# Dense experts: token weights broadcast through DRAM instead of by matmuls, and three gate buffers

**Profiler page.** The page is one execution under the profiler, slowest core; times in us unless marked ns, Lnnn a source line. Parts: engine busy times, 40 slices in busy tenths (PEclk is TensorE's granted clock), DMA queues, the critical chain, the costliest instruction groups (busy, mean ns, idle before and its releaser), DMA issues. The chain is left out here.

```text
span 3672.9 us, 67588 instructions
## 1 busy us (share of the span) xinstructions
PE 2435.5 (66%) x18068; PEld 1504.3 (41%) x18076; DVE 2013.5 (55%) x4737; ACT 1270.0 (35%) x2448; POOL 1778.4 (48%) x1719
## 2 busy tenths in 40 slices
PE   2555558968888869999999754344213342299990
PEld 1333336746666623333333222122112332289980
DVE  2222222338888846666666558887866887011114
ACT  0111113326666524444444255555531110022220
POOL 6777750013333323333333156666633777577772
PEclk9777779979999979999999876666555555555565
DMA  1111100011000030000000011221110000244445
GB/s 28 24 25 25 25 18 17 21 33 30 4 0 0 1 132 0 0 0 0 0 0 0 5 57 57 80 80 58 57 69 9 26 26 25 67 127 127 127 119 138
DMA packets 195166, 150.32 MB, mean 41 GB/s; under 512 B 123143, under 2 KB 167205, under 8 KB 189955
## 3 DMA queue, kind: packets, MB, share of 16 engines
q1 hardware_dynamic: 117868, 90.86, 8.2%
q0 software_dynamic: 30720, 29.62, 3.2%
q10 hardware_dynamic: 46487, 28.82, 2.8%
HBM read 104.63 MB, written 46.73 MB: 41 GB/s over the span
## 5 line engine op out<-in xcount | busy, mean ns | idle before, releaser
L168 POOL DMA_INDIRECT gath<-in_emb,rows_now x384 | 395.6, 1030 | 128.5 <-issue 128.5
L2284 POOL DMA_INDIRECT ys_dram<-y,to x320 | 314.6, 983 | 128.6 <-issue 93.7
L1020 POOL TENSOR_TENSOR hid<-up,wide 126x512 f32<-126x512 f32 (+1 forms) x96 | 121.4, 1265 | 482.2 <-PE ps_d L1293 452.7
L1196 ACT ACTIVATE gate<-ps_g 128x512 f32<-128x512 f32 (+2 forms) x352 | 210.2, 597 | 380.4 <-PE ps_u L1265 288.6
L1950 POOL DMA_INDIRECT xs_dram<-rows,slot_now x256 | 266.3, 1040 | 114.7 <-issue 113.8
L1265 PE MATMUL ps_u<-xw,w 64*128 64x512 f32 x512 | 282.5, 642 | 0.0
L1264 PE MATMUL ps_g<-flt,w 64*128 64x512 f32 x512 | 282.2, 641 | 0.0
L1129 DVE TENSOR_TENSOR hid<-ps_u,gate 128x512 f32<-128x512 f32 x256 | 173.2, 686 | 163.0 <-ACT gate L1196 134.0
L2267 DVE COPY y<-ps_y 128x256 f32<-128x256 f32 x80 | 34.0, 424 | 255.5 <-PE ps_y L2316 254.9
L293 PE MATMUL ps_t<-ident,ys 128*128 128x128 f32 x64 | 17.4, 427 | 234.7 <-DVE ys L244 234.7
L1293 PE MATMUL ps_d<-hid,w 128*64 128x512 f32 x512 | 171.9, 617 | 0.0
(11 more groups left out here) (397 smaller groups left out, 6976.2 us busy)
## 6 DMA issues: line engine op xcount, KB each, us to landing
Bb<-bc_dram SPq DMA_DIRECT2D x16, 1024.0 KB, 4.7
Cb<-bc_dram SPq DMA_DIRECT2D x16, 1024.0 KB, 6.5
w<-in_moe_w ACTq DMA_DIRECT2D x160, 96.0 KB
w<-in_moe_w SPq DMA_DIRECT2D x160, 96.0 KB
xs_dram<-pad SPq DMA_DIRECT2D x8, 1320.0 KB, 13.9
x<-xs_dram SPq DMA_DIRECT2D x80, 132.0 KB
bc_dram<-bc ACTq DMA_DIRECT2D x32, 256.0 KB, 2.0
got<-ys_dram SPq DMA_DIRECT2D x16, 512.0 KB, 5.3
```

The source lines that it names most:

```text
L168: pool.indirect_dma_start(gath[:, b, n, t, :], None, a[f"emb{n + 2}"], bass.IndirectOffsetOnAxis(ap=rows_now[:, b, n, t:t + 1], axis=0), b ...
L1020: pool.tensor_tensor(hid[r, j], up[r, j], wide_s[r, j], ALU.mult).then_inc(s["hid_p"], 1)
L1196: act.activation(gate[r, j % 4], ps_g[r, (j + b) % 2], ACT.Silu).then_inc(s["gated"], 1)
L2284: pool.indirect_dma_start(ys.rearrange("p t d -> (p t) d"), bass.IndirectOffsetOnAxis(ap=to[:, b, t:t + 1], axis=0), y[:, b, t, :], None, ...
```

**Timings so far.**

- time, median of 3 runs: 3676.5 us (3674.95 to 3678.1)
- the profiled execution: 3674.67 us, span 3672.9 us
- mean granted TensorE clock: 0.761 of full speed
- busy in the span: PE 66%, PE weight load 41%, DVE 55%, ACT 35%, POOL 48%
- first and last up matmul of the stage (L1265): 1334.8 and 2071.6 us
- the `ps_w` matmuls (L1276, L1278): 128 of 384 ns and 96 of 395 ns, medians
- transfers that repeat through the stage's blocks: none: 0 GB/s in 1500 to 1593 us

**Reference program.**

```python
flat = _rmsnorm(x, ln2_w).reshape(-1, Cx)                  # [16384, 64]
probs = softmax(flat @ router_w.T)                         # 8 experts
tp, ti = top_k(probs, 2); tp = tp / (sum(tp) + 1e-09)
weights = sum(tp[..., None] * one_hot(ti, 8), axis=1)      # [16384, 8]
for e in range(8):
    hh = silu(flat @ w1[e].T) * (flat @ w3[e].T)           # 170 wide
    out = out + weights[:, e:e + 1] * (hh @ w2[e].T)
```

**Modification.** The weights are kept in float32 and transposed as they are (8 rows). SyncE stores each block's 8 x 512 weights to DRAM, waits for the store, and loads them back broadcast over partitions: two transfers of 512 KB for the four `xw` tiles (`wide_x`) and eight of 84 KB for the three hidden tiles (`wide_r`). The seven matmuls into `ps_w`, ScalarE's three copies out of it and the split into three parts go. The freed PSUM bank becomes a third buffer of `ps_g`. The transpose of the next block's weights moves from chunk 9 to chunk 8, and the first two `xw` products move from chunks 0 and 1 to chunks 1 and 2. SyncE's writing of the padding now stands behind the loads of the last block.

```diff
...
+    wexp = nc.dram_tensor("wexp", (NE, TILES * P), F32).ap()
     with ExitStack() as c:
...
-        wtt = sb("wtt", [24, 2, W], BF16)
+        wtt = sb("wtt", [NE, 2, W])
+        wide_x = sb("wide_x5", [P, 4, W])
         xw = sb("xw5", [P, 4, W])
...
         up = sb("up5", [P, MIXED, W])
-        wide_s = sb("wide5", [P, MIXED, W])
+        wide_r = sb("wide_r5", [P, MIXED, W])
         hid = sb("hid5", [P, SL, W])
...
         pad = sb("pad5", [P, PAD, ROW])
-        ps_g = kit.ps(c, "ps_g5", [P, 2, W])
+        ps_g = kit.ps(c, "ps_g5", [P, 3, W])
         ps_u = kit.ps(c, "ps_u5", [P, 3, W])
-        ps_w = kit.ps(c, "ps_w5", [P, W])
         ps_d = kit.ps(c, "ps_d5", [P, W])
...
         names = ("w_in ready sq_ready var_ready fl_ready flt_done flt_out router lg_out gap_ready th_ready w_ready wtt_done wtt_out "
-                 "ups gated upped wide wide_out xw_ready hid_p down od_out o_done acc_ready out pad_ready padded").split()
+                 "ups gated upped w_stored x_spread r_spread xw_ready hid_p down od_out o_done acc_ready out pad_ready padded").split()
         s = {n: sem(n + "_5") for n in names}
...
+            for dst, src in ((ident[:], a["ident"]), (wr[:], a["moe0_wr"]), (ln2[:], a["ffn_ln2"])):
                 sp.dma_start(dst, src).then_inc(s["w_in"], 16)
...
                 sp.dma_start(dst, src).then_inc(s["w_in"], 16)
+
+            def spread(i, b, later=True):
+
+                here = bass.ds(i * W, W)
+                kit.hold(sp, s["wtt_out"], i + 1)
+                sp.dma_start(wexp[:, here], wtt[:, b]).then_inc(s["w_stored"], 16)
+                kit.hold(sp, s["w_stored"], i * 16 + 16)
+                if later:
+
+                    kit.hold(sp, s["xw_ready"], i * 4)
+                for odd in range(2):
+                    got = wexp.rearrange("(k two) w -> two k w", two=2)[odd:odd + 1, :, here]
+                    sp.dma_start(wide_x[64 - 64 * odd:P - 64 * odd], got.to_broadcast([64, 4, W])).then_inc(s["x_spread"], 16)
+                if later:
+
+                    kit.hold(sp, s["hid_p"], i * MIXED)
+                for j in range(3):
+                    experts = range(j, NE, 3)
+                    for m, e in enumerate(experts):
+                        sp.dma_start(wide_r[REST * j:REST * j + REST, m], wexp[e:e + 1, here].to_broadcast([REST, W])).then_inc(s["r_spread"], 16)
+
+            spread(0, 0, later=False)
+            with sp.Fori(0, BLOCKS // 2 - 1) as i:
+                spread(i * 2 + 1, 1)
+                spread(i * 2 + 2, 0)
+            spread(BLOCKS - 1, 1)
             sp.wait_ge(s["pad_ready"], 1)
...
                 kit.hold(pool, s["upped"], i * CH + j + 3)
-                kit.hold(pool, s["wide_out"], i * MIXED + j + 1)
+                if j == 0:
+                    kit.hold(pool, s["r_spread"], i * (16 * NE) + 16 * NE)
                 kit.hold(pool, s["down"], spent(j, i))
-                pool.tensor_tensor(hid[r, j], up[r, j], wide_s[r, j], ALU.mult).then_inc(s["hid_p"], 1)
+                pool.tensor_tensor(hid[r, j], up[r, j], wide_r[r, j], ALU.mult).then_inc(s["hid_p"], 1)
...
             dve.sem_inc(s["down"], PAIRS + 1)
-            dve.sem_inc(s["xw_ready"], 1)
             dve.sem_inc(s["od_out"], 1)
...
-            for odd in range(2):
-                dve.tensor_copy(spread[:, :, 64 - 64 * odd:128 - 64 * odd], by_expert[:, odd::2, 0:64])
-            dve.tensor_copy(spreadr[:], by_expert[:, :, P:HID])
             dve.tensor_copy(iota[:], iotai[:]).then_inc(s["ready"], 1)
...
                 dve.drain()
-                dve.tensor_tensor(wt[:], hot[:, 0], hot[:, 1], ALU.add)
-                dve.drain()
-                dve.tensor_copy(wb[:, 0], wt[:])
-                dve.drain()
-
-            def parts(n):
-
-                dve.tensor_copy(w3[:, :, 0], wb[:, 0])
-                dve.tensor_tensor(rest[:], wt[:], wb[:, 0], ALU.subtract)
-                dve.drain()
-                dve.tensor_copy(wb[:, 1], rest[:])
-                dve.drain()
-                dve.tensor_copy(w3[:, :, 1], wb[:, 1])
-                dve.tensor_tensor(w3[:, :, 2], rest[:], wb[:, 1], ALU.subtract).then_inc(s["w_ready"], 1)
+                dve.tensor_tensor(wt[:], hot[:, 0], hot[:, 1], ALU.add).then_inc(s["w_ready"], 1)
...
-                kit.hold(dve, s["wide"], i * len(SHARED) + SHARED.index(f"x{k}") + 1)
-                dve.tensor_tensor(xw[:, k], ps_w[:], flt[:, b], ALU.mult).then_inc(s["xw_ready"], 1)
+                if k == 0:
+                    kit.hold(dve, s["x_spread"], i * 32 + 32)
+                dve.tensor_tensor(xw[:, k], wide_x[:, k], flt[:, b], ALU.mult).then_inc(s["xw_ready"], 1)
...
                 for j in range(CH):
-                    if j in (0, 1, 4, 6):
-                        weighted(i, (0, 1, 4, 6).index(j), b)
+                    if j in (1, 2, 4, 6):
+                        weighted(i, (1, 2, 4, 6).index(j), b)
                     hidden(i, j, b)
...
                     if after:
-                        {3: ranked, 4: powers, 5: shares, 6: weights, 7: parts}.get(j, lambda n: None)(i + 1)
+                        {3: ranked, 4: powers, 5: shares, 6: weights}.get(j, lambda n: None)(i + 1)
...
             variance(1)
-            for piece in (ranked, powers, shares, weights, parts):
+            for piece in (ranked, powers, shares, weights):
                 piece(0)
...
                 kit.hold(act, s["wtt_done"], n + 1)
-                act.activation(wtt[:, b], ps_r[0:24, :], ACT.Copy).then_inc(s["wtt_out"], 1)
+                act.activation(wtt[:, b], ps_r[0:NE, :], ACT.Copy).then_inc(s["wtt_out"], 1)
...
-                    act.activation(gate[r, j % 4], ps_g[r, (j + b) % 2], ACT.Silu).then_inc(s["gated"], 1)
-                    if j in (2, 3, 5):
-                        m = (2, 3, 5).index(j)
-                        rm = slice(0, size[m])
-                        kit.hold(act, s["wide"], i * len(SHARED) + SHARED.index(f"r{m}") + 1)
-                        act.activation(wide_s[rm, m], ps_w[rm], ACT.Copy).then_inc(s["wide_out"], 1)
+                    act.activation(gate[r, j % 4], ps_g[r, j % 3], ACT.Silu).then_inc(s["gated"], 1)
                     if before and j == 3:
...
                             curve(i + 1)
-                        if j == 9:
+                        if j == 8:
                             turned(i + 1, 1 - b)
...
                 for t in range(T):
-                    mm = pe.transpose(ps_r[0:24, P * t:P * t + P], w3[:, t].rearrange("p k e -> p (k e)"), ident[:])
+                    mm = pe.transpose(ps_r[0:NE, P * t:P * t + P], wt[:, t], ident[:])
                 mm.then_inc(s["wtt_done"], 1)
...
-                kit.hold(pe, s["gated"], i * CH + j + 1)
+                kit.hold(pe, s["gated"], i * CH + j + (1 if j < 2 else 0))
                 kit.hold(pe, s["upped"], i * CH + j + (1 if j < 2 else 0))
                 lo, hi = slice(0, 64), slice(64, P)
-                g, u = ps_g[r, (j + b) % 2], ps_u[r, j % 3]
+                g, u = ps_g[r, j % 3], ps_u[r, j % 3]
                 if j < MIXED:
...
                     if not odd:
-                        kit.hold(pe, s["xw_ready"], i * 4 + k + 2)
+                        kit.hold(pe, s["xw_ready"], i * 4 + k + 1)
                     one, other = (hi, lo) if odd else (lo, hi)
...
                 mm.then_inc(s["ups"], 1)
-
-            def wide(i, what, b):
-                m = SHARED.index(what)
-                if m in (0, 1, 2, 5):
-                    kit.hold(pe, s["xw_ready"], i * 4 + {0: 1, 1: 2, 2: 3, 5: 4}[m])
-                else:
-                    kit.hold(pe, s["wide_out"], i * MIXED + {3: 1, 4: 2, 6: 3}[m])
-                k = int(what[1])
-                if what[0] == "x":
-                    mm = pe.matmul(ps_w[:], spread[:, k, :], wtt[:, b], start=True, stop=True)
-                else:
-                    mm = pe.matmul(ps_w[0:size[k]], spreadr[:].rearrange("p e h -> p (e h)")[:, 3 * REST * k:3 * REST * k + size[k]], wtt[:, b], start=True, stop=True)
-                mm.then_inc(s["wide"], 1)
...
                         kit.hold(pe, s["wtt_out"], i + 1)
-                    if j < len(SHARED):
-                        wide(i, SHARED[j], b)
                     if before and j in (0, 2, 3):
...
                             router(i + 1, 1 - b)
-                        if j == 9:
+                        if j == 8:
                             turn_weights(i + 1)
...
```

More of the change, by code:

```diff
@@ L884, in dense_experts @@
     size = [3 * REST, 3 * REST, 2 * REST] + [P] * NE
-    SHARED = ("x0", "x1", "r0", "r1", "x2", "r2", "x3")
+    wexp = nc.dram_tensor("wexp", (NE, TILES * P), F32).ap()
     with ExitStack() as c:
@@ L896, in dense_experts @@
         ln2 = sb("ln2", [P, 1])
-        spreadf = sb("spreadf", [24, ROWS])
-        spread = sb("spread", [24, 4, P], BF16)
-        spreadr = sb("spreadr", [24, NE, REST], BF16)
         iota = sb("iota5", [P, T, NE])
@@ L920, in dense_experts @@
```

(15 more changed lines are left out.)

**Estimate beforehand.** TensorE was taken to bound the stage, so work leaving its queue shortens each block. Savings of 82 us less 18 us of added costs gave about 64 us, hence 3612 us, range 3580 to 3665.

**After the run.** New time over old: 1.0444, so slower.

The time is 3839.98 us (median of four runs, 3831.04 to 3847.4) against 3676.27 us: ratio 1.0444, 95% interval 1.0419 to 1.0469. The forecast was 3612 us, faster.

The account below looks back on a forecast made before the run.

Parts of the forecast that it names:

- TensorE bounded the stage before: In the changed stage's steady stretch, TensorE was busy 91.09 of 93 us at full granted clock, VectorE 61.75.
- the seven matmuls into `ps_w`: In TensorE's queue, removing them saves 2.2 to 2.9 us a block, 70 to 93 us over 32 blocks.
- The step that failed: From weights' transpose to first product: 8.6 to 10.4 us beside about 10.5 us of TensorE work; costs 0.3 us a block.
- The forecast's strongest case for slower: At the broadcast load: 2 KB packets land after 10 us, chain 14 us, 3.5 us wait a block, 3715 us; slower 0.15.
- The padding of a later stage: Beside the last block: the padding, 28 us of DMA, may stick out by 2 us.
- Block 0: At the stage's first block: it pays most of the chain once, about 6 us.

**Why the prediction was wrong.**

It forecast 3612 us, and the time is 3840 us. **The main cause of the loss is the new chain from a block's finished weights through DRAM and back, which is longer than the work that covers it, and which every block pays again.** The chain runs from the transposes of the weights through ScalarE's copy, the store and the broadcast load to VectorE's first `xw` product, which TensorE's chunk 3 waits for. With all transfers kept but each block multiplying with the weights loaded for the block before (so that the output is not the model's), the time was 3661 us: 179 us are the exposed chain and what follows from it.

**Right: TensorE bounded the stage before, and the seven matmuls into `ps_w` were worth 2.2 to 2.9 us of its queue in a block.** With the weights one block late and their transposes back at chunk 9, TensorE was busy for 19.9 us of a block (94% of 21.2 us) against 22.8 us before (98% of 23.2 us): 2.9 us less. The stage was 66 us shorter than before (670.9 us against 736.8), of which the padding took 18 back.

**The step that failed: the chain was put at 8.6 to 10.4 us, with 10.5 us of TensorE's work beside it, so that it nearly fits and costs 0.3 us a block.** The work was right: 10.3 us in a block read at full clock, and 11.8 in the one before it, partly at the lower clock. The chain was 13.5 us, TensorE waited 2.9 us a block for the first product, and the mis-sized term is the broadcast load: 9.5 us from issue to first product, where 4.7 to 6.5 us were taken from 1 MB loads of a later stage. Those read one run of 8 KB into each of 128 partitions, in one transfer; this one reads runs of 2 KB, in two transfers to 64 partitions each. With the source laid out in 8 KB runs, landing fell from 7.6 to 5.7 us and the time to 3743 us. So the run length is a part of it. The rest stays open: also with 8 KB runs the DMA engines, busy throughout, moved 222 GB/s, where the loads of the later stage have 386 GB/s of busy time, and one transfer to all 128 partitions was not tried.

**Why a few us cost so much: the chain closes a loop.** VectorE makes the weights of the next block behind the `xw` products of this one, in one queue. In one block of the trace the first product started at 1505.41 us, the next weights were ready at 1520.48, and the next first product started at 1533.47: 15.1 us on VectorE (12.8 of them busy) and 13.0 us through TensorE, ScalarE and DRAM make the block of 28.1 us. With 8 KB runs the two parts were 13.3 and 11.3 us in one block. The forecast's strongest case for slower had the load at 10 us, and so nearly the right load, and gave 3715 us: it counted only TensorE's wait for that load, 3.5 us a block, and neither the wait for the weights at the transposes nor the lower clock, both below.

**Not seen: the load has two consumers.** The transfers for the hidden products of chunks 0 to 2 (`wide_r`) come last and are needed at the first down matmuls. In the changed kernel itself TensorE waited only 5 us in all for them, while the wait for the first consumer stood ahead of them. When the load for `xw` was split so that its first part came early, the time stayed at 3847 us, and TensorE waited 161.6 us at the down matmuls instead. With the load split and that second consumer one block late as well, it was 3667 us.

**Not seen: at chunk 8 the weights are not ready.** The diff moved the transposes one chunk forward, and the seven matmuls that had slowed TensorE's way to them were gone: TensorE came to them 1.6 us before VectorE had the weights ready, in each block (50.2 us in the stage). With the weights one block late, moving the transposes back to chunk 9 took the time from 3661 to 3630 us.

**Not seen, and mostly a consequence: the clock.** The granted clock was 0.87 in the stage (1.00 before): behind 46 of 62 waits for an `xw` product or for the weights (1340 to 2222 us; the clock read in one us of the stretch behind each) TensorE fell to the lower of its two levels, 1.2 GHz (0.51 in 1506 to 1512 us), and was back at 2.4 GHz in the stretch after that (1.00 in 1512 to 1518.5); behind the other 16 it stayed at 2.4 GHz. The Trainium skill, "TensorE: Matmul & The Clock Gate", section "HAM oscillation — how this bites in real kernels", describes a loop whose wait for data makes each round begin at the low clock; the trace agrees for most rounds, not for all. But when extra matmuls filled the wait for the first product and the clock was 0.95, the time fell by 20 us only: waits took the place of the time that the matmuls gave back, since the loop told above, and not TensorE, set the block.

**The ends.** The padding of a later stage, put behind the last block's loads, was to stick out by 2 us. TensorE's idle time before the next stage's first matmul rose from 8.55 to 15.47 us, 7 us, and to 26.7 us in the kernel with the weights one block late and the transposes at chunk 9, the fastest: the shorter the stage, the more of it shows. Block 0 was to cost 6 us; its first up matmul of chunk 3 started 2 us later.

The 4.6 us more a block (27.8 less 23.2) divide so: TensorE's busy time would be 2.9 us less at full clock (19.9 us); it was 23.1 us, so 3.2 us are put down to the lower clock as what is left over; and the idle time rose from 0.4 to 4.7 us, most of it the waits of 2.9 and 1.6 us. The third gate buffer was not tried by itself.

**What to carry to other kernels.**

A path through DRAM inside a loop must be compared with the loop it closes through the engines' queues, not with the spare time of the busiest engine: find the instruction that waits for it, and ask what behind that instruction in the same queue starts the next trip. If the data can be made one iteration earlier, the latency goes out of the loop (tried here only with the weights of other tokens; a kernel that makes the right ones a block earlier was not built); shortening the transfer for one consumer while another waited for the end of the same queue moved nothing. The Trainium skill, "DMA: Bandwidth & Descriptors", section "Rules for kernel authors", says to issue a transfer early and to wait for it late; here the same transfers, issued at the same place and waited for one block later, were worth 179 us.

**What the runs showed of the hardware.**

Broadcast loads with 2 KB runs moved 62 GB/s with the DMA engines 31% busy, that is 200 GB/s of busy time. In a later stage of the kernel before, the `Bb` and `Cb` loads, one 8 KB run broadcast to 128 partitions, moved 33.56 MB in 600 us at 14.5%, 386 GB/s, and the stores to `bc_dram`, with 2 KB runs, 6.29 MB at 2.7%, some 388 GB/s (queue: packets, MB, share; 2167 to 2767 us of before):

```profile
q1 hardware_dynamic: 4608, 33.56, 14.5%
q10 hardware_dynamic: 3456, 6.29, 2.7%
```

The Trainium skill, "DMA: Bandwidth & Descriptors", section "Specifications", gives 512 B as the least transfer for line rate. The stores agree; the broadcast loads were slow in spite of longer runs. So runs of 2 KB are not slow in every pattern, and with 8 KB runs the same load, in two halves of 64 partitions, had 222 GB/s of busy time. Which other difference makes the rate was not tried.

VectorE's product of two SBUF tiles took 0.69 us, but up to 1.25 us in some places: at 1512.07 us, with GpSimd's three multiplications under way from 1509.05 to 1512.76 us. The product from PSUM before the change never took more than 0.69 us:

```profile
L1138 DVE TENSOR_TENSOR xw<-wide_x,flt x128: 682/693/1250, 1335.9 to 2211.1; 128x512 f32<-128x512 f32 x128
```

(min, median and max in ns, of after.) The Trainium skill, "SBUF — State Buffer", section "SBUF: two separate sides", says that a VectorE operation with two SBUF inputs and a GpSimd operation that reads SBUF lock each other out. The trace agrees: the product took 0.56 us longer there and ended 0.56 us after GpSimd's multiplications. It lies in the 15.1 us on VectorE told above; what this adds to a block was not measured by itself.
